# Spreading the row hats of two deformable-convolution samplers by DMA instead of making them on TensorE, ScalarE and VectorE

### Which function is being tuned?

```python
def deform_conv(x, offset, weight, stride, pad, dil):      # pad 2, dilation 2, 9 taps
    dy, dx = offset[:, 0::2], offset[:, 1::2]
    ys = base_y + ky * dil + dy                            # one place per tap and pixel
    xs = base_x + kx * dil + dx
    ...                                                    # bilinear sample of x at (ys, xs), zero outside
    return einsum('oik,bikhw->bohw', weight, sampled)

off1 = conv2d(x, w_off1, b_off1)
out = relu(bn(deform_conv(x, off1, w_dc1)))
off2 = conv2d(out, w_off2, b_off2)
out = relu(bn(deform_conv(out, off2, w_dc2)) + x)
```

### Which lines change?

The y hats are no longer made for each unit on all 128 partitions. They are made once for 8 image rows at a time ("chunk") on 96 partitions: the offsets go to DRAM and back in compact form, GpSimd adds a constant for each row, ScalarE makes the distances in two operations, VectorE the hats, and the result goes to DRAM. For each unit two DMAs then read it from there, repeated over 8 columns, into one of three slots. VectorE does both groups' products; GpSimd does none. The convolution's weights are applied in two halves, in two units of three, ahead of a part of the x distances; x parts are made three units ahead. ScalarE does both copies out of the banks in two units of three.

```diff
+HAT_SLOTS = 3
+CHUNK_ROWS, SOURCE_ROWS = 8, TILE_ROWS
+CHUNKS_Y, UNITS_PER_CHUNK = H // CHUNK_ROWS, 6
+PLANES = 3 * NIMG
+COMPACT = SOURCE_ROWS * PLANES
...
+        ahead = [part for unit in self.units[2:] for part in unit.coords]
+        self.items = self.items + ahead[0:1]
+        ahead = ahead[1:]
         self.first = len(self.items)
         for unit in self.units:
-            todo = self.units[unit.u + 2].coords if unit.u + 2 < len(UNITS) else []
-            final = [("f", unit.u // 3 - 1)] if unit.u % 3 == 1 and unit.u >= 4 else []
-            turn = [("t", unit.u // 3 - 2)] if turns and unit.u % 3 == 1 and unit.u >= 7 else []
-            cut = len(todo) if final else (len(todo) + 1) // 2
-            unit.inside, unit.behind = todo[:cut], todo[cut:] + final + turn
+            todo, ahead = ahead[0:2], ahead[2:]
+            row, phase = unit.u // 3 - 1, unit.u % 3
+            final = [("f", row, phase)] if row >= 0 and phase < 2 else []
+            turn = [("t", row)] if turns and row >= 0 and phase == 2 else []
+            unit.inside, unit.behind = todo[0:1], final + turn + todo[1:2]
...
-def rows_pe(nc, m, cv, bank, u, strips):
...
+def final_pe(nc, m, cv, bank, row, part):
 
     for tap in range(TAPS):
         for side in range(2):
             for g in range(2):
                 half = half_of(2 * side, g)
                 rows = slice(C * half, C * half + C)
-                moving = sampled_rows(m, rows, row, 2 * side, tap)
-                out = final_out(m, slice(C * g, C * g + C), bank + side)
+                moving = sampled_rows(m, rows, row, part, 2 * side, tap)
+                out = ap(m.ps[C * g:C * g + C, bank + side, :], [[BANK // 2, 2], [1, PLACES // 2]])
                 last = nc.tensor.matmul(out, cv.w_dc[rows, tap, :], moving, start=(tap == 0),
                                         stop=(tap == TAPS - 1 and cv.k == 0), skip_group_check=True)
...
+            pe.wait_ge(cv.taken, 2 * (3 * (item[1] + 1) + item[2]))
...
+            pe.wait_ge(cv.taken, 2 * unit.u)
+        for strip in unit.strips:
+            for c in range(TC):
+                sample(unit, strip, c)
+            if strip is unit.strips[0]:
+                for _ in unit.inside:
+                    item_pe(n)
+                    n += 1
...
+def takers(unit):
+
+    return "av" if unit.u % 3 == 2 else "aa"
+
+
+def weigh(nc, dve, m, cv, unit):
+
+    dve.wait_ge(cv.hy_loaded[unit.u % HAT_SLOTS], 2 * 16 * (unit.u // HAT_SLOTS + 1))
+    dve.wait_ge(cv.hats, unit.u + 1)
+    for strip in unit.strips:
+        n = strip.count
+        if n >= SLOTS:
+            dve.wait_ge(cv.sampled, n - SLOTS + 1)
+        for g in range(2):
+            hy = ap(m.hy[:, unit.u % HAT_SLOTS, g, strip.hats:], [[TILE_COLS, 3 * TC], [ROW_HATS, strip.n], [1, WIN_COLS]])
+            hx = ap(m.hx[:, unit.u % HAT_SLOTS, g, strip.first * WIN_COLS:],
+                    [[UNIT_ROWS * WIN_COLS, 3 * TC], [WIN_COLS, strip.n], [1, WIN_COLS]])
+            dst = ap(m.s[:, n % SLOTS, g, :], [[strip.n * WIN_COLS, 3 * TC], [WIN_COLS, strip.n], [1, WIN_COLS]])
+            nc.vector.tensor_tensor(dst, hy, hx, ALU.mult).then_inc(cv.s_ready, 1)
 
 
...
+        if takers(unit) == "aa":
+            take(nc.scalar.copy, m, cv, unit, 2).then_inc(cv.taken, 1)
...
+        chunk, step = divmod(unit.u, UNITS_PER_CHUNK)
+        if chunk + 1 < CHUNKS_Y and step < 2:
+            chunk_distances(nc, act, m, cv, chunk + 1, step)
...
+    chunk_rows(nc, pool, m, cv, 1)
+    for tile_row in range(TR):
+        if cv.k == 0:
+            stage(tile_row)
+        if tile_row % 2 == 0 and tile_row // 2 + 2 < CHUNKS_Y:
+            chunk_rows(nc, pool, m, cv, tile_row // 2 + 2)
+
+
+def chunk_rows(nc, pool, m, cv, chunk):
+
+    pool.wait_ge(cv.hyin, 4 * 16 * (chunk + 1))
+    rows = m.hyin[0:COMPACT, :].rearrange("p (k r c) -> p k r c", k=3, c=W)
+    nc.gpsimd.tensor_tensor(rows, rows, m.hy_bias[0:COMPACT, 0:CHUNK_ROWS].unsqueeze(1).unsqueeze(3).to_broadcast(
+        [COMPACT, 3, CHUNK_ROWS, W]), ALU.add).then_inc(cv.near, 1)
+
+
+def chunk_distances(nc, act, m, cv, chunk, lower):
+
+    if lower == 0:
+        act.wait_ge(cv.near, 3 * chunk + 1)
+        if chunk:
+            act.wait_ge(cv.hyw, 4 * 16 * chunk)
+    nc.scalar.activation(
+        ap(m.hat[0:COMPACT, lower * HAT_ROW:], [[ROW_HATS, CHUNK_ROWS], [HAT_PITCH, 3], [1, W]]),
+        ap(m.hyin[0:COMPACT, :], [[W, CHUNK_ROWS], [CHUNK_ROWS * W, 3], [1, W]]),
+        ACT.Abs, bias=m.hy_bias[0:COMPACT, CHUNK_ROWS + lower:CHUNK_ROWS + lower + 1]).then_inc(cv.near, 1)
+
+
+def chunk_hats(nc, dve, m, cv, chunk):
+    dve.wait_ge(cv.near, 3 * (chunk + 1))
+    hat = m.hat[0:COMPACT, :]
+    nc.vector.tensor_scalar(hat, hat, 1.0, 1.0, ALU.min, ALU.subtract).then_inc(cv.hyc_ready, 1)
 
 
...
-        dve.wait_ge(cv.emptied, cv.plan.count[unit.coords[-1]])
-        hat = m.hy[:, unit.u % 2, :, 0:unit.hat_rows * HAT_ROW]
-        nc.vector.tensor_scalar(hat, hat, 1.0, 1.0, ALU.min, ALU.subtract).then_inc(cv.hats, 1)
...
-        take_waits(dve, cv, unit)
-        take(nc.vector.tensor_copy, m, cv, unit, 2).then_inc(cv.taken[1], 1)
+            weigh(nc, dve, m, cv, units[unit.u + 1])
+        if takers(unit) == "av":
+            take_waits(dve, cv, unit)
+            take(nc.vector.tensor_copy, m, cv, unit, 2).then_inc(cv.taken, 1)
         if unit.u + 2 < len(units):
             hats(units[unit.u + 2])
+        chunk, step = divmod(unit.u, UNITS_PER_CHUNK)
+        if chunk + 1 < CHUNKS_Y and step == 2:
+            chunk_hats(nc, dve, m, cv, chunk + 1)
 
 
 
...
+        if bank == 1:
+            if cv.k:
+                act.wait_ge(m.convs[0].hyw, CHUNKS_Y * 4 * 16)
+            for lower in range(2):
+                chunk_distances(nc, act, m, cv, 0, lower)
...
+        if bank == 1:
+            chunk_hats(nc, dve, m, cv, 0)
...
+    def dump_offsets(half):
+        sp.wait_ge(cv.off_ready, 4 * half + 3)
+        sp.dma_start(cv.off_dram[half].rearrange("g p n -> p g n"), m.off32[:, 2 * half:2 * half + 2, :]
+                     ).then_inc(cv.dumped, 16)
+
+    def dump_parts(half, g):
+        sp.wait_ge(cv.split, 3 * (2 * half + g + 1))
+        sp.dma_start(cv.scratch[half, g].rearrange("k p n -> p k n"), m.parts[:, 2 * half + g, :, :]
+                     ).then_inc(cv.bounced[half][g], 16)
+
+    def read_parts(half, g, axis, done):
+        r = 32 * (2 * g + axis)
+        source = cv.scratch[half, g].rearrange("k (j t) n -> (k j) t n", j=4)[:, TAPS * axis:TAPS * (axis + 1), :]
+        sp.dma_start(m.off[r:r + ROW_COORD, half, :, :], source).then_inc(done, 16)
+
+    def read_chunk(chunk):
+        half, part = divmod(chunk, 2)
+        sp.wait_ge(cv.dumped, 16 * (half + 1))
+        cols = slice(part * CHUNK_ROWS * W, (part + 1) * CHUNK_ROWS * W)
+        for row in range(SOURCE_ROWS):
+            source = cv.off_dram[half].rearrange("g (j t) n -> (g j) t n", j=4)[:, 0:TAPS, cols]
+            sp.dma_start(m.hyin[row * PLANES:(row + 1) * PLANES, :], source).then_inc(cv.hyin, 16)
+
+    def write_chunk(chunk):
+        sp.wait_ge(cv.hyc_ready, chunk + 1)
+        for row in range(SOURCE_ROWS):
+            dst = cv.hat_dram[:, row, :, 2 + CHUNK_ROWS * chunk:2 + CHUNK_ROWS * (chunk + 1), :]
+            sp.dma_start(dst, m.hat[row * PLANES:(row + 1) * PLANES, :]).then_inc(cv.hyw, 16)
+
+    def read_unit(u):
+        unit = cv.plan.units[u]
+        if u >= HAT_SLOTS:
+            sp.wait_ge(cv.s_ready, 2 * cv.plan.units[u - HAT_SLOTS + 1].before)
+            sp.wait_ge(cv.hy_loaded[u % HAT_SLOTS], 2 * 16 * (u // HAT_SLOTS))
+        if u % UNITS_PER_CHUNK == 0 and u // UNITS_PER_CHUNK < CHUNKS_Y:
+            sp.wait_ge(cv.hyw, 4 * 16 * (u // UNITS_PER_CHUNK + 1))
+        first, n = unit.hat_first, unit.hat_end - unit.hat_first
+        plane = 3 * (H + 4) * ROW_HATS
+        for g in range(2):
+            at = cv.hat_dram[4 * g, 0, unit.ky, 2 + unit.base + first, :]
+            source = bass.AP(at.tensor, at.offset, [[plane, 16], [0, TILE_COLS], [1, n * ROW_HATS]])
+            sp.dma_start(m.hy[:, u % HAT_SLOTS, g, first * ROW_HATS:(first + n) * ROW_HATS], source
+                         ).then_inc(cv.hy_loaded[u % HAT_SLOTS], 16)
+
+    dump_offsets(0)
+    dump_parts(0, 0)
+    read_chunk(0)
+    dump_parts(0, 1)
+    for g in range(2):
+        sp.wait_ge(cv.bounced[0][g], 16)
+        read_parts(0, g, 1, cv.moved[0])
+    dump_offsets(1)
+    write_chunk(0)
+    for g in range(2):
+        dump_parts(1, g)
+    for u in range(HAT_SLOTS):
+        read_unit(u)
+    for g in range(2):
+        sp.wait_ge(cv.bounced[1][g], 16)
+        read_parts(1, g, 1, cv.moved[1])
+    read_chunk(1)
     for half in range(HALVES):
         for g in range(2):
-            sp.wait_ge(cv.split, 3 * (2 * half + g + 1))
-            for j in range(4):
-                sp.dma_start(cv.scratch[half, g, :, j, :, :].rearrange("k t n -> t k n"),
```

(130 more changed lines are left out.)

73 lines of the change are left out of this document (42 added, 31 removed).

### Where does the old version spend its time?

The page is one execution under the profiler, slowest core; times in us unless marked ns, Lnnn a source line. Parts: engine busy times, 40 slices in busy tenths (PEclk is TensorE's granted clock), DMA queues, the critical chain, the costliest instruction groups (busy, mean ns, idle before and its releaser), DMA issues.

```text
span 710.6 us, 31801 instructions
## 1 busy us (share of the span) xinstructions
PE 531.5 (75%) x14586; PEld 391.5 (55%) x14586; DVE 461.9 (65%) x554; ACT 365.5 (51%) x558; POOL 292.0 (41%) x275
## 2 busy tenths in 40 slices
PE   5667778877785787877776677888888888884556
PEld 1146566655521666546655555766766767763343
DVE  0579877897306888787872726667666666657533
ACT  0265665655313656456651445666666666653521
POOL 4046666675200556654650334443434434321400
PEclk9858989999987589899999668999999999997768
DMA  8320000000004000000001720000000000000002
GB/s 305 76 50 4 4 4 4 4 4 4 4 5 89 15 4 4 4 4 4 4 4 35 159 85 3 4 0 0 0 0 0 0 0 0 0 2 1 0 2 119
DMA packets 6398, 17.90 MB, mean 25 GB/s; under 512 B 1869, under 2 KB 4237, under 8 KB 5573
## 3 DMA queue, kind: packets, MB, share of 16 engines
q1 hardware_dynamic: 6286, 16.24, 8.3%
HBM read 12.37 MB, written 3.87 MB: 23 GB/s over the span
## 4 chain that ended last, share of the span: by engine, by line
PE 47%; DVE 24%; ACT 12%; issue 9%; DMA 5%; POOL 2%; SPq 1%; ACTq 0%; DVEq 0%; POOLq 0%
PE banks L301 13%; PE banks L234 9%; PE banks L859 5%; DVE y L357 5%; PE banks L888 4%; DVE stats L1069 4%; DVE y L1071 4%; ACT hy L390 3%; DVE y L334 3%; ACT hy L1030 3%; PE banks L915 2%; DMA off<-in_places_dram 2%; DVE hy L431 2%; PE banks L934 2%; PE banks L959 2%
## 5 line engine op out<-in xcount | busy, mean ns | idle before, releaser
L357 POOL TENSOR_TENSOR y<-hy,hx 128x576 f32<-128x576 f32 (+1 forms) x92 | 166.8, 1832 | 180.4 <-DVE hy L431 177.9
L301 PE MATMUL banks<-y,xt 32*64 32x144 f32 (+1 forms) x5888 | 143.2, 318 | 57.3 <-DVE y L334 42.1
L301 PEld LDWEIGHTS banks<-y,xt 32*64 32x64 f32 x5888 | 122.6, 147 | 74.8 <-issue 57.2
L357 DVE TENSOR_TENSOR y<-hy,hx 128x576 f32<-128x576 f32 (+1 forms) x92 | 113.2, 1268 | 5.1 <-PE banks L301 0.5
L1147 POOL TENSOR_TENSOR y<-y,stats 128x1024 f32<-128x1024 f32 x32 | 60.9, 1902 | 105.3 <-DVE stats L1079 105.2
L384 ACT ACTIVATE hx<-banks 128x576 f32<-128x576 f32 x100 | 65.0, 654 | 68.0 <-PE banks L186 64.7
L390 ACT ACTIVATE hy<-banks 128x768 f32<-128x768 f32 (+1 forms) x92 | 70.2, 813 | 13.6 <-PE banks L204 13.2
L234 PE MATMUL banks<-y,w_dc 64*64 64x256 f32 x1152 | 72.0, 404 | 4.1 <-DVE y L334 2.3
L1069 DVE TENSOR_REDUCE stats<-banks 128x16 f32<-128x1024 f32 x32 | 39.2, 1225 | 55.1 <-PE banks L888 55.0
L334 DVE COPY y<-banks 128x768 f32<-128x768 f32 x50 | 47.6, 951 | 41.2 <-PE banks L301 41.2
L915 PE MATMUL banks<-identity,y 128*128 128x128 f32 x256 | 49.3, 297 | 30.3 <-ACT hy L1030 27.0
(11 more groups left out here) (141 smaller groups left out, 836.8 us busy)
## 6 DMA issues: line engine op xcount, KB each, us to landing
src<-in_x_dram SPq DMA_DIRECT2D x4, 578.0 KB, 5.9
y<-in_w_dram SPq DMA_DIRECT2D x1, 2080.0 KB
xt<-in_xt_dram SPq DMA_DIRECT2D x1, 2048.0 KB, 11.6
off<-in_w_dram SPq DMA_DIRECT2D x2, 1024.0 KB
out_dram<-tokens SPq DMA_DIRECT2D x4, 512.0 KB, 2.6
offsets_dram<-tokens SPq DMA_DIRECT2D x32, 54.0 KB
off<-offsets_dram SPq DMA_DIRECT2D x16, 108.0 KB
w_dc<-in_w_dc_dram SPq DMA_DIRECT2D x2, 288.0 KB, 9.1
```

The costliest lines, as they stand in the source:

```text
L301: last = nc.tensor.matmul(ap(out, [[UNIT_ROWS * PITCH - 2, 3], [PITCH, strip.n], [1, WIN_COLS]]), m.xt[32 * j:32 * j + 32, strip.tile_row, ...
L357: multiply(dst, hy, hx, ALU.mult).then_inc(cv.s_ready[g], 1)
```

### What were the times without the change?

| part | value |
|---|---|
| timed runs, median | 722.91 us |
| the profiled execution's own time, and its span | 712.39 us, 710.6 us |
| first sampler's first matmul, second's | 37.75 us, 227.16 us |
| busy in the span: TensorE, VectorE, ScalarE, GpSimd | 531.5, 461.9, 365.5, 292.0 us |
| row distances on TensorE (L204), their absolute values on ScalarE (L390), their hats on VectorE (L431) | 41.8, 70.2, 45.9 us |
| convolution weights on TensorE (L234) | 72.0 us |
| copies out of the banks: one on ScalarE, one on VectorE (L334) | 795 ns, 951 ns each |
| DMA over the span | 17.90 MB, 25 GB/s |

### Faster or slower?

The kernel now needs 7.5% more time.

The changed kernel takes 771.56 us (median of 10 runs) beside 718.6 us of the kernel before in the same runs: a ratio of 1.075, 95% interval 1.070 to 1.080. The profiled execution spans 768.3 us, 57.7 us more than the span before.

What follows compares the result with a forecast made beforehand. The products of hats set the samplers' pace before the change, TensorE after it. From 722.9 us, less 55 for fifty units, plus 11 for the starts and 5 for chunks and queueing: 684 us, range 660 to 716.

Steps and rivals of the forecast that it cites:

- The products: VectorE in both samplers: 3.68 products a unit at 0.76 us make 2.8 us, 4.0 us with x hats and copies.
- The reads fit into the pace: Hat reads in both samplers: 0.84 MB a unit at 285 GB/s takes 3 us, inside the pace.
- 5.1 us a unit: TensorE's pace in the samplers: 4.8 less 0.8, plus 0.4 for halved convolution matmuls and 0.7 for waits on copies.
- The start: Start of each sampler: four DMA trips in a row, 2 us or more each; 5 to 6 us later, twice, 11 us.
- the 55 us of the forecast: Both samplers: about 55 us saved over fifty units, with TensorE setting the pace at 5.1 us a unit.
- The way to the other side: DMA in the samplers at half rate: 7 us a unit, fifty units lose about 38 us, kernel 770 us; slower 0.11.

### Why was the prediction wrong?

The forecast was 684 us, faster; the kernel takes 771.6 us. The main cause is that the reads of the spread hats, 0.84 MB a unit, delay the fetches of TensorE's own instructions, which come by DMA in packets of 16 KB: TensorE stood on issue, waiting for nothing else that the profile shows, for 30.8 us in the first sampler. The reads cost 51 to 54 us of time. Leaving the reads out brought the changed kernel from 771.6 to 720.8 us; making them with no product waiting for them gave 775.1 us; unused reads in the kernel before took it from 716.0 to 742.7 us.

- **The products (right).** The forecast took 0.76 us a product, as one had been seen in the kernel before; measured were 744 ns on average. VectorE and ScalarE stopped setting the pace: TensorE's wait for VectorE's copies in the first sampler fell from 20.0 to 3.8 us.
- **The reads fit into the pace (this step failed).** The forecast compared 0.84 MB at 285 GB/s, 3 us, with 5.1 us a unit and took the reads as hidden in that pace, with 5 us in all for chunks and queueing. As to the hats that was nearly right: they came late at times (VectorE waited 51 us), but taking that wait away while keeping the traffic gained nothing. What the sum left out is that packets of instructions start later beside the reads. The changed kernel's first sampler has 17 stalls of TensorE on issue over 0.35 us. Each ended 1.25 to 1.60 us after a packet had landed, and each at the same place in a run of 256 of TensorE's instructions, which is about what a packet holds (35 packets for 9088 instructions). Four of them began before the packet that ended them had even been started, by up to 1.5 us; of the 23 stalls without the reads none did. The Trainium skill, page "DMA: Bandwidth & Descriptors", section "Queues, rings and completion order", says that a DMA engine takes turns between its queues a whole packet of descriptors at a time. The late starts agree with that; how many descriptors were in a packet no run here shows.
- **5.1 us a unit (this step failed too).** The sum took 4.4 us of TensorE's work, 0.4 of it for the halved convolution matmuls, and 0.7 us of waits for copies; waits on instructions had no term in it. Without reads a unit took 5.8 us (19 units from 80 to 190 us): 4.6 us of work, 0.1 of waits for copies and 1.1 of waits on issue, with a packet of instructions starting every 3.8 us. Halving the convolution matmuls added 2432 instructions, taking the row distances off removed only 768. With the matmuls whole again and no reads the kernel took 693.7 us, and a unit 5.25 us (20 units from 80 to 185 us), with 0.1 us of waits on issue and 0.6 for copies. So the halving cost 27 us, about 0.5 us a unit where the sum had 0.4, but as waits on instructions and not only as work. That is with the reads left out; what it costs beside them was not tried. The Trainium skill, page "Runtime: NRT & Kernel Launch", section "Instruction fetch mechanics", says that the cost of crossing from one 16 KiB block of 256 instructions to the next is mostly hidden. Here it was not, with 22.5 us of waits on issue in the first sampler even without the reads, and the measurement decides.
- **The start (mis-sized).** The forecast was 11 us for both samplers, from four DMA trips at 2 us or more each. The 2.11 us that it read in the trace is the time in which four transfers were issued, not a trip. In the changed kernel's first sampler the four trips took 2.7, 5.5, 7.1 and 4.0 us, from the first issue to when what waited for them went on. Sampling began 9.0 us later than before in the first sampler (50.60 instead of 41.65 us) and 6.5 us later in the second. Up to the third unit's first matmul the first sampler lost 16.9 us (67.77 instead of 50.83 us) and the second 13.6 us, counted from the end of the first (57.6 instead of 44.0 us): 30.5 us. The forecast had the trip of the first chunk ahead of the offsets' second half, but not the second chunk's distances, before which ScalarE stood 10 us with the copies behind them in its order. Moving the second chunk's read ahead shortened TensorE's stall behind it from 8.8 to 1.9 us, but the time only fell to 766.5 us, within the uncertainty of the two.
- **The sum as it came out.** In the profiled executions the two starts cost 30.5 us and everything behind them 27.2 us: 57.7 us in all. Without reads the starts cost 30.2 us and the rest was 21.4 us shorter than before. So the faster units were worth 21.4 us, the starts took more than that, and the reads took another 48.6 us on top. With the convolution matmuls whole too, the starts cost 31 us and the rest was 52 us shorter than before, near the 55 us of the forecast. These are single executions, and runs of the kernel before alone spread from 712.7 to 725.2 us.
- **The way to the other side.** The forecast's counter-case, 770 us, named instruction fetches in passing, but priced late hats at 7 us a unit. The time came out, and the unit too (17 units from 80 to 200 us, 7.06 us each), but by luck: with the traffic kept and the hats not waited for the kernel was as slow, so late hats were not what a unit's time went into. It was 5.2 us of TensorE's work at a granted clock of 0.86, 1.7 us of waits on issue and 0.2 of waits for copies.
- **The clock.** The granted clock stood longer at the lower of its two levels (0.50, 1.2 instead of 2.4 GHz): 0.82 on average in the first sampler with the reads and 0.92 without, so the same matmuls took 124.8 us (reads made, nobody waiting for them) instead of 113.4. These 11.4 us are part of the 28.9 us by which the reads made that sampler longer. In the changed kernel the clock was at 0.50 from 110.5 to 113.9 us, right behind a stall of 3.05 us. High traffic went with the upper level too (1.00 at a DMA share of 0.96), and hardly any with the lower (0.50 at 0.02), so the stalls are the likelier reason; no run separates the two. The starts lengthened the lower level as well: in the changed kernel it lasted to 76.4 us, before to 55.0 us, and what that cost was not measured.

### What carries over to other kernels?

As this case shows, a DMA that nobody waits for need not be free when an engine runs a long unrolled program of short instructions: look at the instruction queue in the profile, and at waits on issue between instructions of one group, before adding traffic. When TensorE has many short matmuls, count its instructions beside its busy time: splitting a matmul in two to fill a gap can cost more in fetches than the gap, as the halving did here. A packet queue with a small share of DMA time (0.9% here) can still be what an engine waits for. Work placed early in an engine's order ahead of what others need, like the second chunk's distances here, has to be ready by then, or its whole path stands.

### What did the runs show of the hardware?

- A stall of TensorE on issue ended 1.2 to 1.7 us after a 16 KB instruction packet had landed, in all 195 stalls over 0.35 us in sampling, in both samplers of the seven kernels traced. Within a sampler, all of them ended at the same place, to within one, of TensorE's instructions counted in runs of 256.
- From 80 to 195 us the packets started 3.8 us apart in the kernel without reads (a transfer took 1.2 us of it), 4.6 us at most; in the changed kernel, with 138 GB/s of traffic in that sampler, 4.7 us apart on average and 8.2 at most.
- In the four kernels with such reads 26 of 140 of these stalls began before the packet that ended them had been started, in the three without none of 55.
- Reads that nothing depends on, at 119 GB/s in the first sampler, made the kernel before 3.4% slower.
- TensorE's granted clock was at its upper level (1.00) at a DMA share of 0.96 and at its lower (0.50) at a share of 0.02.
